# A four-stage graph network: how the gather passes read tile numbers, make transposed one-hots and hold relation rows

**Profiler page.** How to read it: one execution, slowest core, us unless ns; L and a number is a source line. 1 busy time by engine, 2 the same in 40 slices (tenths; PEclk the granted TensorE clock), 3 DMA queues, 4 the chain that set the end, 5 groups by cost and what they waited for, 6 DMA issues and landing times.

```text
span 8870.9 us, 150479 instructions
## 1 busy us (share of the span) xinstructions
PE 6919.2 (78%) x42252; PEld 5734.3 (65%) x42253; DVE 3623.6 (41%) x10691; ACT 2668.6 (30%) x7377; POOL 2488.7 (28%) x3799
## 2 busy tenths in 40 slices
PE   2666666689999999996767776479999996666666
PEld 1222222279999999995555554379989994555555
DVE  4888888810000001113555556512222222444443
ACT  1888888810000001111111111312223332222222
POOL 1111111101111111114666663001111113666664
PEclk9888888889999999996777777789999996888888
DMA  3444444487787787772333333388886662333332
GB/s 89 166 165 165 162 162 165 164 284 265 265 315 262 265 319 259 252 250 89 83 84 82 84 84 89 112 292 284 280 318 224 228 225 78 99 100 99 99 99 77
DMA packets 664646, 1593.47 MB, mean 180 GB/s; under 512 B 87463, under 2 KB 302520, under 8 KB 664185
## 3 DMA queue, kind: packets, MB, share of 16 engines
q1 hardware_dynamic: 534441, 1221.78, 38.9%
q0 software_dynamic: 129872, 366.85, 14.1%
HBM read 1199.09 MB, written 395.63 MB: 180 GB/s over the span
## 4 chain that ended last, share of the span: by engine, by line
PE 31%; issue 7%; another core or an unknown queue 5%; DVE 5%; DVEq 2%; DMA 2%; ACT 2%; SPq 0%; POOL 0%; ACTq 0%; POOLq 0%
PE psum L1080 13%; PE psum L1320 5%; PE psum L1290 3%; PE psum L1224 2%; DVEq L2041 1%; DVE acc L2038 1%; PE psum L1302 1%; PE psum L1039 1%; PE psum L1029 1%; PE psum L941 1%; PE psum L1212 1%; DMA slab<-adj 1%; PE psum L1037 1%; PE psum L1200 1%
## 5 line engine op out<-in xcount | busy, mean ns | idle before, releaser
L1080 PE MATMUL psum<-X,slab 128*128 128x256 f32 x24990 | 3206.4, 288 | 78.9 <-DMA slab<-adj 73.6
L1080 PEld LDWEIGHTS psum<-X,slab 128*128 128x128 f32 x24990 | 3090.0, 194 | 109.1 <-DMA slab<-adj 76.8
L1164 PE MATMUL psum<-hot_j,hot_key 128*128 128x392 bf16 x2348 | 688.0, 380 | 510.8 <-ACT hot_key L1422 418.1
L2038 DVE TENSOR_TENSOR acc<-acc,psum 128x264 f32 (+1 forms) x1660 | 699.4, 421 | 801.9 <-PE psum L1320 298.4
L1404 ACT ACTIVATE key_sq<-iota_row,edge_key 128x128 f32<-128x128 f32 x2348 | 813.7, 394 | 119.6 <-DVE staged L1874 2.3
L1929 DVE SCALAR_TENSOR_TENSOR staged<-staged,keep_all,psum 128x392 fp32r<-128x392 f32 x1174 | 727.6, 620 | 253.7 <-PE psum L1164 222.0
L1164 PEld LDWEIGHTS psum<-hot_j,hot_key 128*128 128x128 bf16 x2348 | 154.9, 102 | 985.4 <-ACT hot_key L1422 783.8
L1951 DVE SCALAR_TENSOR_TENSOR s_x<-psum,rdeg,s_own 128x256 f32<-128x256 f32 x245 | 118.6, 484 | 1369.9 <-DMA s_own<-own_dram 694.4
L794 POOL DMA_DIRECT2D table<-s_tab x147 | 79.5, 541 | 2073.0 <-DVE s_tab L1897 2030.0
L766 POOL TENSOR_TENSOR ends_fold<-fold,ends_all 128x16 fp32r<-128x16 f32 x1174 | 268.8, 229 | 1347.4 <-PE psum L1174 1324.4
L1174 PE MATMUL psum<-staged,ends_fold 128*16 128x392 f32 x1174 | 646.0, 550 | 0.5 <-DVE staged L1929 0.4
(11 more groups left out here) (354 smaller groups left out, 8906.4 us busy)
## 6 DMA issues: line engine op xcount, KB each, us to landing
slab<-adj SPq DMA_DIRECT2D x385, 1344.0 KB, 6.4
slab<-adj SPq DMA_DIRECT2D x315, 896.0 KB, 5.8
adj<-staged SPq DMA_DIRECT2D x1174, 196.0 KB, 1.9
X<-table SPq DMA_DIRECT2D x35, 1792.0 KB, 13.7
table<-s_tab POOLq DMA_DIRECT2D x147, 256.0 KB, 2.8
s_own<-own_dram POOLq DMA_DIRECT2D x245, 128.0 KB, 5.2
own_dram<-s_out POOLq DMA_DIRECT2D x147, 128.0 KB, 5.5
table<-s_tab SPq DMA_DIRECT2D x49, 256.0 KB, 2.1
```

What stands on the lines that cost most here:

```text
L1080: last = nc.tensor.matmul(sums_of(parity, j), slab[:, c % SLABS, u, j * P:(j + 1) * P], X[:, d, half * D:(half + 1) * D], start=(d == 0 an ...
L1164: last = nc.tensor.matmul(psum[:, s % 4, 0:J], hot_key[:, s % 4, h, :], hot_j[:, s % 4, h, :], start=(h == 0), stop=(h == 1))
L2038: V.tensor_tensor(a, a, psum[:, bank, 0:w], ALU.add).then_inc(sem("summed"), 1)
```

**Old kernel.**

| | before |
|---|---|
| median of 3 runs | 8870.18 us |
| profiled execution, its own time / its span | 8872.75 us / 8870.9 us |
| mean granted TensorE clock | 0.877 |
| busy: PE / DVE / ACT / POOL | 6919.2 / 3623.6 / 2668.6 / 2488.7 us |
| DMA moved | 1593.47 MB, mean 180 GB/s |
| within 100 us of the attention pass (4700 to 4800): PE / DVE / ACT / POOL busy | 68.5 / 57.2 / 16.5 / 60.8 us, clock 0.76 |
| within 100 us of the relation pass (8000 to 8100): PE / DVE / ACT / POOL busy | 66.1 / 44.4 / 20.8 / 63.7 us, clock 0.82 |

**Reference program.**

```python
h = relu(layernorm(x)); x = x + gnn0(h)   # h@W_in, then 3 x relu(mean_agg(h)@W_agg + h@W_self + b), @W_out
h = relu(layernorm(x)); x = x + gat(h)    # 8 heads of 32
#   e = leaky_relu(a_src[src] + a_dst[dst]); softmax over the edges of a dst (and a self loop)
#   out = segment_sum(xh[src] * alpha, dst) + bias; batch norm; + its input
h = relu(layernorm(x)); x = x + sage(h)   # 2 x silu(layernorm((x + mean_agg(x)) @ W.T + b))
h = relu(layernorm(x)); x = x + rel(h)
#   msgs = edge_nn(h[src], W_rel[r], b_rel[r]) with r = the edge's relation (0 or 1),
#          edge_nn = relu(relu(x@W.T+b)@W.T+b)
#   agg = segment_sum(msgs, dst); gates = agg @ W_ih.T + b_ih + b_hh; a cell; three dense layers
```

**Change tried.** A half's five tile numbers (6 bits each) are packed in one 32-bit word in preparation; TensorE and VectorE read one register per half in place of five and take the numbers out by shifts and masks. The transposed one-hots of the attention pass are no longer transposes: each half's local nodes are broadcast to all partitions by a DMA, and ScalarE makes `relu(1 - 2 (node - partition)^2)` of them, with two buffers of `onehot_t` and two banks of logits. VectorE adds a step's sum when that step's matmul is done, not when the half's are. The relation table holds each row as two float32r parts, high and remainder (2 KB per row in place of 1 KB); the gathers fetch both and two float32r matmuls sum them.

```diff
-        rel_table = dram("rel_table", (2 * NP, D))
+        rel_table = dram("rel_table", (2 * NP, 2 * D))
+            rel_rows = sb("rel_rows", [P, 2 * U, 2 * D], F32R, scope=other)
+            rel_onehot = sb("rel_onehot", [P, U, P], F32R, scope=other)
...
+        def tiles_in(word):
+            return [((word >> TILE_BITS * v) & ((1 << TILE_BITS) - 1)).with_bounds(min_val=0, max_val=T - 1) for v in range(HALF)]
+        def half_words(eng, regs, n, count):
+            eng.load(regs[0:count], half_row[0:1, bass.ds(n, count)])
+            return [tiles_in(eng.snap(r)) for r in regs[0:count]]
...  (SyncE: local nodes, one DMA per half)
+            def nodes_in(n, r):
+                sp.wait_ge(*ev("loc_sq", n + 1))
+                sp.dma_start(loc_all[:, r, :, :].rearrange("p v e -> p (v e)"),
+                             loc_dram[bass.ds(n * HALF, HALF), :].rearrange("v e -> (v e)").unsqueeze(0).broadcast_to([P, HALF * P])
+                             ).then_inc(sem(f"loc_in{r}"), 16)
...  (GpSimd)
-                        to = homes[r][:, u, :] if g == GAT else homes[r][:, u, 0:D]
+                        to = homes[r][:, u, :] if g == GAT else rel_rows[:, r * HALF + u, :].bitcast(F32)
...  (TensorE, attention pass)
-            def onehots_T(n, r):
-                pe.wait_ge(*ev("onehot", n * HALF + (ONEHOTS[GAT] + HALF)))
-                for v in range(HALF):
-                    last = nc.tensor.transpose(ps_oh[:, v, :], onehot[:, r * HALF + v, :], ident[:])
-                last.then_inc(sem("oh_T"), 1)
-            def step_tiles(n, count):
-                nc.tensor.load(regs[0:count * HALF], step_row[0:1, bass.ds(n * HALF, count * HALF)])
...
             def gat_half(n, r, tiles):
-                ahead = not isinstance(n, int) or n + 2 < HALVES
-                if ahead:
-                    onehots_T(n + 2, (r + 2) % 4)
+                tiles = tiles and [nc.tensor.snap(tile) for tile in tiles]
...  (TensorE, relation pass)
-                        nc.tensor.matmul(psum[:, u % GB, 0:D], onehot[:, u, :], homes[r][:, v, 0:D],
-                                         start=True, stop=True).then_inc(sem("mm"), 1)
+                        for half in range(2):
+                            last = nc.tensor.matmul(psum[:, u % GB, 0:D], rel_onehot[:, u, :], rel_rows[:, r * HALF + v, half * D:(half + 1) * D],
+                                                    start=(half == 0), stop=(half == 1))
+                        last.then_inc(sem("mm"), 1)
...
-            edge_pass({1: slot_T} | {3 + b: gates_P(BANK_P, (0, 2), b, "ig") for b in range(2 * Q)}
-                      | {3 + 2 * Q + b: gates_P(BANK_T, (3,), b, "o") for b in range(Q)},
-                      {4: layer_P("1", ...), 6: layer_P("2", ...), 8: layer_P("3", ...)})
+            edge_pass({2: slot_T} | {4 + b: gates_P(BANK_P, (0, 2), b, "ig") for b in range(2 * Q)}
+                      | {4 + 2 * Q + b: gates_P(BANK_T, (3,), b, "o") for b in range(Q)},
+                      {3: layer_P("1", ...), 5: layer_P("2", ...), 7: layer_P("3", ...)})
...  (ScalarE)
-                nc.scalar.copy(onehot_t[:, 0:4, :], ps_oh[:, 0:4, :])
-                nc.scalar.copy(onehot_t[:, 4:HALF, :], ps_oh[:, 4:HALF, :]).then_inc(sem("oh_t"), 1)
+                nc.scalar.activation(loc_sq[:], loc_all[:, r, :, :], ACT.Square, bias=part_less[:, 0:1]).then_inc(sem("loc_sq"), 1)
...
+                nc.scalar.activation(onehot_t[:, r % 2, :, :], loc_sq[:], ACT.Relu, bias=ones[:, 0:1], scale=-2.0).then_inc(sem("oh_t"), 1)
...
-                        nc.scalar.activation(s_tab[:, parity, r * D:(r + 1) * D].bitcast(F32), ps, ACT.Relu).then_inc(sem(f"s1_v{r}"), 1)
+                        nc.scalar.activation(s_rel[:, r, 0:D], ps, ACT.Relu).then_inc(sem(f"s1_v{r}"), 1)
...  (VectorE, last dense stage)
+            def s1_low(t):
+                dve.wait_ge(*ev("s1_v1", t + 2))
+                for r, ps in enumerate((PS1, PS2)):
+                    last = V.scalar_tensor_tensor(out=s_rel[:, r, D:2 * D], in0=ps, scalar=0.0, in1=s_rel[:, r, 0:D].bitcast(F32), op0=ALU.max, op1=ALU.subtract)
+                last.then_inc(sem("s1_low"), 1)
...  (VectorE, attention and relation pass)
-                if not first:
-                    dve.wait_ge(*ev("mm", n * HALF + U))
                 for v in range(HALF):
                     if not first:
-                        add_sums((n - 1) * HALF + v, GAT, v, tiles[v], GW, wait=False)
+                        add_sums((n - 1) * HALF + v, GAT, v, tile, GW)
...
-                    V.load(slot_regs, turn_row[0:1, bass.ds(i * TW + READ, 2)])
+                    tiles = sum(half_words(V, regs, i * 2, 2), [])
+                    tile = V.snap(tiles[0])
+                    V.load(slot_regs, turn_row[0:1, bass.ds(i * TW + READ, 1)])
```

More of the change, by code:

```diff
@@ L35, in build @@
     SB = -(-(STEPS + HALF) // P)
+    TILE_BITS = 6
+    assert T < 1 << TILE_BITS and HALF * TILE_BITS < 32
     B = 7
@@ L261, in build @@
             rb = sb("rb", [P, B, D], scope=scope)
-            tab_b = sb("tab_b", [P, B, 2 * D], F32R, scope=scope)
-        HOMES = 4
+            with ExitStack() as one:
+                ring = sb("ring", [P, U, GW], scope=one)
+                onehot = sb("onehot", [P, 2 * U, P], scope=one)
+                loc_all = sb("loc_all", [P, HOMES, HALF, P], BF16, scope=one)
+                loc_sq = sb("loc_sq", [P, HALF, P], scope=one)
+                zlog = sb("zlog", [P, HALF, HEADS], scope=one)
+                zlog2 = sb("zlog2", [P, HALF, HEADS], scope=one)
+                z_under = sb("z_under", [P, HALF, HEADS], scope=one)
+                den = sb("den", [P, B, HEADS], scope=one)
+                bn_a = sb("bn_a", [P, D], scope=one)
+                bn_b = sb("bn_b", [P, D], scope=one)
+                bn_mean = sb("bn_mean", [P, D], scope=one)
+                tab_b = sb("tab_b", [P, B, 2 * D], F32R, scope=one)
+            with ExitStack() as other:
+                rel_rows = sb("rel_rows", [P, 2 * U, 2 * D], F32R, scope=other)
+                rel_onehot = sb("rel_onehot", [P, U, P], F32R, scope=other)
         homes = [ring[:, 0:HALF, :], ring[:, HALF:U, :], tbuf[:, B - HALF:B, :],
@@ L275, in build @@
         GB = HALF
-        ps_oh = psum[:, 5:7, :].rearrange("p b (f c) -> p (b f) c", c=P)
-        ps_log = psum[:, 7, 0:HALF * 2 * HEADS].rearrange("p (u h) -> p u h", u=HALF)
+        ps_log = [psum[:, 5 + n, 0:HALF * 2 * HEADS].rearrange("p (u h) -> p u h", u=HALF) for n in range(2)]
         PS1, PS2 = psum[:, 7, 0:D], psum[:, 7, D:2 * D]
@@ L933, in _ @@
         def _(pe):
-            regs = [pe.alloc_register(f"pe_tile{u}") for u in range(4 * HALF)]
+            regs = [pe.alloc_register(f"pe_tile{u}") for u in range(4)]
             def cols(at, n):
@@ L1195, in _, with logits @@
             pe.wait_ge(*ev("dst_tab", 1))
-            def onehots_T(n, r):
-                pe.wait_ge(*ev("onehot", n * HALF + (ONEHOTS[GAT] + HALF)))
+            def logits(n, r, tiles):
+                pe.wait_ge(*ev("oh_t", n + 1))
+                if not isinstance(n, int) or n >= 2:
+                    pe.wait_ge(*ev("z_less", n - 1))
                 for v in range(HALF):
-                    last = nc.tensor.transpose(ps_oh[:, v, :], onehot[:, r * HALF + v, :], ident[:])
-                last.then_inc(sem("oh_T"), 1)
-            def step_tiles(n, count):
-                nc.tensor.load(regs[0:count * HALF], step_row[0:1, bass.ds(n * HALF, count * HALF)])
[L1205 to L1210, removed]
-                for v in range(HALF):
-                    last = nc.tensor.matmul(ps_log[:, v, :], onehot_t[:, v, :],
-                                            dst_tab[:, bass.ds(nc.tensor.snap(tiles[v], min_val=0, max_val=T - 1), 1), :].rearrange("p t h -> p (t h)"),
+                    last = nc.tensor.matmul(ps_log[r % 2][:, v, :], onehot_t[:, r % 2, v, :],
+                                            dst_tab[:, bass.ds(tiles[v], 1), :].rearrange("p t h -> p (t h)"),
                                             start=True, stop=True)
@@ L1489, in gat_half @@
             def gat_half(n, r):
[L1490 removed]
+                for ahead, f in ((3, lambda: put_indices(n + 3, (r + 3) % 4, GAT, idx_by_dst)), (2, lambda: nodes_onehot(n + 2, (r + 2) % 4)),
                                  (1, lambda: weights(n + 1, (r + 1) % 4))):
@@ L1678, in _ @@
             V = nc.vector
-            regs = [dve.alloc_register(f"dve_tile{u}") for u in range(4 * HALF)]
-            slot_regs = [dve.alloc_register(f"dve_slot{n}") for n in range(2)]
+            regs = [dve.alloc_register(f"dve_tile{u}") for u in range(4)]
+            slot_regs = [dve.alloc_register("dve_slot")]
             def then(ins, name, value=1):
@@ L1843, in _ @@
             last.then_inc(sem("edge_f"), 1)
+            dve.wait_ge(*ev("edge_f", 2))
+            V.tensor_copy(loc_rows[:], edge_f[:, 1, :, :]).then_inc(sem("loc_rows"), 1)
```

(37 more changed lines are left out.)

80 lines of the change are left out of this document (42 added, 38 removed), and 2 rows, old and new, of the table TILE_EVENTS.

**Forecast.** GpSimd's gathers were to lead both edge passes, though not fully reaching their floor: 8870 - 187 (attention) - 199 (relation) + 20 (last dense stage) = 8504 us; predicted 8500 us, range 8370 to 8720 us.

**Effect.** The edit cost 1.8% of the run time.

The changed kernel takes 9036.98 us (median of 8 runs, 9012.31 to 9046.24) against 8871.01 us of the kernel before beside it (8867.21 to 8875.42): ratio 1.0184, 95% interval 1.0173 to 1.0195. It is slower by 1.8%.

What follows compares the result with a forecast made beforehand.

Steps and rivals of the forecast that it cites:

- GpSimd then leads; the arithmetic takes some back: Both edge passes: GpSimd's gathers set the pace, not fully reached, as register arithmetic and ScalarE's two longer operations cost some.
- holes of 10.5 us: Attention loop head, per four halves: chain time in which nothing seen works; one read of twenty tile numbers takes 4.47 us there.
- GpSimd's floor: Both edge passes: gathers at 1.30 us each bound four attention halves at 26.0 us, a relation turn at 13.0 us.
- 27.8 us per four halves, 13.6 us per turn: Expected loop times after the change, from 32.3 and 16.0 us; 187 us saved in attention, 199 us in relation.
- was to save 199 us: Relation pass: a turn falls from 16.0 to 13.6 us, 2.4 us saved on each of 83 turns.
- Its float32r matmuls: Relation pass: two float32 records of 0.215 us per step become two float32r matmuls of 0.128 us, saving 1.7 us per turn.
- The slower side that the forecast named: Relation rows of 2 KB slow gathers from 1.30 to 1.80 us, 166 us more, 9056 us total; chance of slower 0.09.
- the extraction eats the attention pass's gain: Attention pass, within the slower case: taking tile numbers out of packed words cancels the expected saving, 187 us.
- The last dense stage: Two more vector operations and a doubled, single-buffered store for each of 49 tiles, mostly under adjacency work: 20 us cost.

**Why the prediction was wrong.**

**The main cause.** The attention pass lost 119.0 us and the relation pass 59.7 us. What made the attention pass slower is the pair of register arithmetic (shifts and masks) and a wait for each step's matmul that the change puts on VectorE between the steps. While GpSimd issues gathers back to back, some of these small instructions take 0.7 us each instead of 0.05 us: 473 of them, 339 us in sum, against one in the kernel before. With VectorE reading its tile numbers into registers as before, all else of the attention pass as changed, that pass took 1282.4 us instead of 1453.1 us. With the packed words kept, but one wait per half, it took 1300.7 us. With words and waits kept, and a small write of GpSimd's put behind each gather to space them out, no such long instruction was left and the pass took 1377.9 us, though GpSimd did more. (The first and the third of these runs were on a second chip, where the kernel before is some 25 us faster; each of the two differences is well above that.) That TensorE and VectorE pass the delay to and fro, step by step, is how the trace can be read, but is not shown: TensorE's matmuls waited for VectorE's messages for 325.1 us, while of VectorE's idle time before its sums only 42.7 us is put down to TensorE and 434.0 us to nothing that the profile sees.

With registers on VectorE in the relation pass too, and its gates and layers at the old steps, that pass took 1306.2 us instead of 1389.1 us, and the kernel 0.9966 (0.9952 to 0.998) of the time before, instead of 1.0184.

**"GpSimd then leads; the arithmetic takes some back": this step failed.** The forecast found holes of 10.5 us per four halves (20 steps) of the attention pass and 4.7 us per turn (10 steps) of the relation pass at the loop heads and took them for gain, down to little above GpSimd's floor: 27.8 us per four halves, 13.6 us per turn. Measured are 1453.1 / 830 x 20 = 35.0 us and 1389.1 / 83 = 16.7 us. The holes did shrink: the register read at the attention loop's head fell from 4.475 to 0.964 us, and "another core or an unknown queue", the name of the 10.5 us holes, from 5% to 1% of the page's chain of waits. But the register arithmetic was written off in a clause, without a price. In the attention pass its long instructions on VectorE alone came to 339 us. The trace of before could not show this for VectorE, which had one register instruction per sum, none over 88 ns. It did show that such instructions can be long: in the relation pass 252 of SyncE's last 0.6 to 1.6 us, among them a move and a register operation with medians of 699 and 700 ns.

**How the parts act together.** Packed words and the wait per step, put on VectorE in the kernel before, cost its attention pass 12.9 us, though they made 322 long instructions: there VectorE's reads fell from 184.7 to 39.9 us, and TensorE still has its own reads of twenty registers, 191 us in the pass. Either can have hidden them; neither was tested alone. In the changed kernel words with one wait per half take 1300.7 us, registers with a wait per step 1282.4 us, words with a wait per step 1453.1 us. Neither the words nor the finer waits are slow there by themselves; adding the second to the first costs 152 us on one chip. The same swap, from registers and one wait per half to words and a wait per step, costs 12.9 us in the kernel before and 132.6 us in the changed one (1320.5 to 1453.1 us). What in the rest of the changed pass makes it dear stays open.

**The relation pass** was to save 199 us and lost 60 us. Its float32r matmuls saved about what was forecast, though each was sized too low: 443.8 / 1660 = 0.267 us of busy time per matmul against 0.128 us forecast, where the three float32 groups of the pass before have (225.8 + 129.1 + 90.2) / 1297 = 0.343 us per record between 7800 and 8871 us against 0.215 us, so 1.5 us saved per turn against 1.7 us forecast. The trace has more waits in their place: with the layers moved one step ahead TensorE stood before them for 163 us of 800 us (74.2, 15.7 and 73.2 us before the first, second and third), where it was 18.5 us before the change, all before the second. VectorE had no long instruction in this pass. Moving the layers back did not help while VectorE kept its packed words: the kernel took 9039.27 us, as the changed one, and 349 long instructions appeared on VectorE in that pass. The register reads and the old steps together gave 1306.2 us. Yet TensorE's waits in that run are no shorter in sum, so they do not explain the gain. The new steps with register reads were not run. So how the 83 us divide between the two, and by what path they are lost, stays open.

**The slower side that the forecast named** was rows of 2 KB slowing the gathers to 1.80 us, 9056 us in all. The time came near that number for another reason: that it did is luck. A gather's mean was 994 ns, against 998 ns before with 1 KB, and with rows of 2 KB the relation pass took 1306.2 us once the register reads and the old steps were back. The half of that sentence in which the extraction eats the attention pass's gain was the half that happened, and more.

**The last dense stage** was priced at 20 us for two more VectorE operations and doubled stores per tile. From the last sum of the attention pass to the first of the relation pass it took 2006.8 us against 2009.2 us: nothing.

**What even the kernel with register reads did not reach.** It was 0.34% faster than the kernel before, 0.9966 x 8871 = 8841 us, 341 us above the forecast of 8500 us. Its passes took 30.9 us per four halves and 15.7 us per turn, above GpSimd's 26.0 and 13.0 us, so that GpSimd does not lead even without the main cause. They are 51.7 and 23.2 us shorter than before by the traces, but these are of two chips; on one chip the whole kernel gains 30 us. TensorE's own unpacking then has 297 long instructions in the attention pass. And TensorE ran there at a granted clock of 0.67 (4700 to 4800 us) instead of 0.76, nearer to the 1.2 GHz level; the matmuls that sum the messages took 503 to 625 ns instead of 419 to 574 ns. How much each of the two holds, and that the lower clock comes from the transposes being gone, was not shown.

**What to carry to other kernels.**

- Register arithmetic on a sequencer is not free filling between tensor operations. Beside back-to-back indirect gathers price it from a trace in which it already runs there, on whichever engine. If it must stand between steps that wait for each other, try reading the finished numbers into registers once per loop: with a wait per step, twenty reads in one instruction of 4.5 us were far cheaper here than four reads and some 35 more small instructions (1282.4 against 1453.1 us). With one wait per half they were 20 us dearer (1320.5 against 1300.7 us).
- Finer waits pay only if the engine that honours them can issue in time. Try a finer wait and a heavier issue path one at a time: against registers with one wait per half, the packed words gained 20 us here, the finer wait 38 us (on another chip, which can account for 25 of them), and the two together lost 133 us.
- A hole in the chain is worth its length only if what then follows is priced too.

**What the runs showed of the hardware.**

- Register, wait and branch instructions of VectorE, TensorE and SyncE can take 0.7 us or twice that, where 0.03 to 0.07 us is usual. In the attention pass of the changed kernel most on VectorE begin from the fifth gather of a run on. They vanish on all engines when the start of one gather lies 1.45 us after the last instead of 1.25 us, with runs of at most five before GpSimd waits again. Which of the two, the spacing or the shorter run, does it was not separated. Runs of ten gathers are not enough by themselves: VectorE's loop with register reads and one wait per half had none or one of them beside such runs, and in the relation pass of the kernel before VectorE had none while SyncE had 252.
- The loading of the kernel's code does not fit as their cause. The page's queue rows of the changed kernel are

```profile
q8 instruction: 258, 4.23, 0.2%
q14 instruction: 77, 0.63, 0.0%
```

  and one instruction packet falls into its attention pass between 4170 and 5420 us, two in the kernel before. The Trainium skill, page "Runtime: NRT & Kernel Launch", section "Instruction fetch mechanics", says that an engine's instructions come in blocks of 16 KiB; the trace agrees with 4.23 MB in 258 packets, 16.4 KB each. What makes the instructions long was not found; no run here tells more than when they come.
- A register read on VectorE took 4.475 / 20 = 0.22 us per register before and 0.964 / 4 = 0.24 us after. The Trainium skill, page "Runtime: NRT & Kernel Launch", section "Instruction fetch mechanics", gives about 200 ns per register, also for several in one read; the trace agrees for these. TensorE's read of twenty took 4.722 us, 0.24 us each, but its read of four 0.332 us, 0.08 us each, which is less than that rule gives.
- Gathering 128 rows of 2 KB occupied GpSimd no longer than 128 rows of 1 KB (994 and 998 ns), while the DMA rate between 8000 and 8100 us rose from 101 to 175 GB/s.
